# Self-attention's rows are turned once, and the keys' product reads every fourth column

### What is the reference?

```python
def _ln(x, g, b, eps=1e-05):
    m = jnp.mean(x, axis=-1, keepdims=True)
    v = jnp.mean(jnp.square(x - m), axis=-1, keepdims=True)
    return (x - m) / jnp.sqrt(v + eps) * g + b

def _mha(s, t, kv_w, q_w, o_w, o_b, mask):
    kv = s @ kv_w
    k, v = jnp.split(kv, 2, axis=-1)
    q = t @ q_w
    k, v, q = (_heads(k), _heads(v), _heads(q))
    scores = jnp.einsum('bhqd,bhkd->bhqk', q, k) * D ** (-0.5)
    scores = jnp.where(mask[:, None] == 0, jnp.float32(-1000000000.0), scores)
    attn = jax.nn.softmax(scores, axis=-1)
    o = jnp.einsum('bhqk,bhkd->bhqd', attn, v)
    ...
    return o @ o_w + o_b

def step(t, p):
    ...
    tn = _ln(t, norm_g, norm_b)
    t = _mha(tn, tn, skv, sq, sow, sob, tgt_mask) + t      # self-attention
    tn = _ln(t, norm_g, norm_b)
    t = _mha(src, tn, ckv, cq, cow, cob, src_mask) + t     # cross-attention
    tn = _ln(t, pg, pb)
    t = t + (jax.nn.relu(tn @ w1 + b1) @ w2 + b2)
    return (t, None)
```

### What was edited?

The second turn, `ident_blocks` and its one-time copy on GpSimd go away. `sa.tnT` becomes 128 columns wide. The keys' product still has its columns in block order, but now gets them by its access pattern on `sa.tnT`: 32 elements at a step of four float32 (16 bytes), four times, instead of 128 neighbouring ones. Its outputs, the other products and the order of all steps stay as they are.

```diff
--- before.py
+++ after.py
@@ -767,11 +767,8 @@
                 self.z_done, self.turned = sem(f"{name}_z_done"), sem(f"{name}_z_turned")
                 self.tnT_ready, self.tb_ready = sem(f"{name}_tnT_ready"), sem(f"{name}_tb_ready")
 
-        sa, ca, ff = Norm("sa", 2), Norm("ca"), Norm("ff")
-
-
-        ident_blocks = buf("ident_blocks", [S, BLK, S // BLK])
-        tn_rows, tn_blocks = sa.tnT[:, 0:S], sa.tnT[:, S:2 * S]
+        sa, ca, ff = Norm("sa"), Norm("ca"), Norm("ff")
+
 
         const_done, zeros_done, l3_in, loaded = (sem(k) for k in ("const_done", "zeros_done", "l3_loaded", "loaded"))
         sa_mask_set, ca_mask_set, keys_set, vals_set = (sem(k) for k in ("sa_mask_set", "ca_mask_set", "keys_set", "vals_set"))
@@ -1097,8 +1094,6 @@
                         need(st.z_done, k)
                         free(users, name)
                         last = halves(bank[:, 0:S], st.z[:, :], ident[:, :])
-                        if st is sa:
-                            last = halves(bank[:, S:2 * S], st.z[:, :], ident_blocks[:, :, :].rearrange("p j c -> p (j c)"))
                         last.then_inc(st.turned, 1)
 
                     def sa_turn(k):
@@ -1121,19 +1116,19 @@
                         need(sa.tnT_ready, k)
                         need(w_q[i].ready, k)
                         free(pj_users[i], f"query{i}")
-                        project_T(wq, tn_rows, pj[i], i, q_done[i])
+                        project_T(wq, sa.tnT[:, :], pj[i], i, q_done[i])
 
                     def key(i, k):
                         need(sa.tnT_ready, k)
                         need(w_k[i].ready, k)
                         free(pj_users[i], f"key{i}")
-                        project_T(wk, tn_blocks, pj[i], i, k_done[i])
+                        project_T(wk, sa.tnT[:, :].rearrange("p (c j) -> p j c", j=BLK), pj[i], i, k_done[i])
 
                     def value(i, k):
                         need(sa.tnT_ready, k)
                         need(w_v[i].ready, k)
                         free(pj_users[i], f"value{i}")
-                        halves(pj[i][:, :], tn_rows, wv[:, i * 512:(i + 1) * 512]).then_inc(v_done[i], 1)
+                        halves(pj[i][:, :], sa.tnT[:, :], wv[:, i * 512:(i + 1) * 512]).then_inc(v_done[i], 1)
 
                     def ca_query(i, k):
                         need(ca.tnT_ready, k)
@@ -1408,8 +1403,7 @@
                 nc.gpsimd.memset(mhalf[:, :], -0.5).then_inc(zeros_done, 1)
                 for i in range(2):
                     nc.gpsimd.memset(c_probs[i][:, :, :, :], 0.0).then_inc(zeros_done, 1)
-                nc.gpsimd.tensor_copy(ident_blocks[:, :, :], ident[:, :].rearrange("p (c j) -> p j c", j=BLK)).then_inc(zeros_done, 1)
-                pool.wait_ge(zeros_done, 4)
+                pool.wait_ge(zeros_done, 3)
                 pool.sem_inc(const_done, 1)
 
                 def body(n, at):
```

### What did one profiled run look like?

One profiled execution on the slowest core, in us unless ns is written; L12 is line 12 of the kernel. 1 busy time (PEld: TensorE's weight loads), 2 busy tenths in 40 slices (PEclk: granted clock), 3 DMA queues, 4 the chain that ended last, 5 costly groups with the idle time before them and its releaser, 6 DMA issues. The chain is left out here.

```text
span 2244.9 us, 96794 instructions
## 1 busy us (share of the span) xinstructions
PE 2172.3 (97%) x31408; PEld 1836.2 (82%) x31408; DVE 1741.2 (78%) x8634; ACT 1851.1 (82%) x7449; POOL 1425.8 (64%) x2635
## 2 busy tenths in 40 slices
PE   7779999999999999999999999999999999999977
PEld 5657888888888888888888888888888888888856
DVE  3547888888888888888888888888888888888854
ACT  2249888888888888888888888888888888888842
POOL 1236766766766666667667667667667667667641
PEclk9889999999999999999999999999999999999988
DMA  7534444545444545444544444544444554444430
GB/s 168 122 86 105 95 100 105 122 116 126 97 94 105 128 113 124 101 95 101 128 118 120 100 101 96 129 123 115 102 104 93 127 125 116 96 105 98 96 84 19
DMA packets 279576, 241.29 MB, mean 107 GB/s; under 512 B 45052, under 2 KB 271460, under 8 KB 279524
## 3 DMA queue, kind: packets, MB, share of 16 engines
q1 hardware_dynamic: 279444, 240.18, 45.4%
q10 hardware_dynamic: 80, 0.49, 0.1%
HBM read 31.89 MB, written 1.05 MB: 15 GB/s over the span
## 5 line engine op out<-in xcount | busy, mean ns | idle before, releaser
L1464 POOL TENSOR_TENSOR L_probs<-L_probs,L_part 128x512 f32<-128x512 f32 x384 | 395.7, 1041 | 436.6 <-DVE L_part L1590 436.6
L1340 ACT ACTIVATE L_probs<-L_masked,L_least 128x128 f32<-128x128 f32 x1536 | 594.9, 392 | 15.9 <-DVE L_least L1571 3.0
L1340 ACT ACTIVATE L_c_probs<-L_c_masked,L_c_least 128x120 f32<-128x120 f32 x1536 | 582.3, 384 | 1.2 <-DVE L_c_least L1571 1.1
L1464 POOL TENSOR_TENSOR L_c_probs<-L_c_probs,L_c_part 128x480 f32<-128x480 f32 x384 | 382.5, 997 | 7.4 <-DVE L_c_part L1590 3.6
L1571 DVE CUSTOM_DVE_ANT_0 L_masked<-bank,L_sa_mask_now 128x128 f32<-128x128 f32 x1536 | 350.0, 284 | 47.9 <-PE bank L1150 28.1
L1571 DVE CUSTOM_DVE_ANT_0 L_c_masked<-bank,L_ca_mask_now 128x120 f32<-128x120 f32 x1536 | 331.7, 277 | 6.2 <-PE bank L1150 1.0
L1340 ACT ACTIVATION_READ_ACCUMULATOR L_probs<-L_masked,L_least 128x1 f32 x1536 | 294.6, 192 | 0.0
L1340 ACT ACTIVATION_READ_ACCUMULATOR L_c_probs<-L_c_masked,L_c_least 128x1 f32 x1536 | 291.5, 190 | 0.0
L1603 DVE STREAM_TRANSPOSE L_blocks<-L_probs 128x1024 f32<-128x1024 f32 x192 | 237.7, 1238 | 6.2 <-POOL L_probs L1464 6.2
L1603 DVE STREAM_TRANSPOSE L_c_blocks<-L_c_probs 128x1024 f32<-128x1024 f32 x192 | 238.6, 1243 | 3.4 <-POOL L_c_probs L1464 2.0
L1150 PE MATMUL bank<-L_kT,L_qT 64*128 64x128 f32 x3072 | 223.1, 285 | 3.0 <-DVE L_least L1571 3.0
(11 more groups left out here) (167 smaller groups left out, 4430.8 us busy)
## 6 DMA issues: line engine op xcount, KB each, us to landing
L_pT<-L_blocks SPq DMA_DIRECT2D x768, 128.0 KB, 2.7
L_c_pT<-L_c_blocks SPq DMA_DIRECT2D x768, 128.0 KB, 2.7
comb_q<-in_caqT SPq DMA_DIRECT2D x6, 512.0 KB, 3.9
comb_o<-in_L_xattn_ca_ow SPq DMA_DIRECT2D x6, 512.0 KB, 5.5
L_cq<-L_cq_all SPq DMA_DIRECT2D x12, 256.0 KB, 2.9
L_sa_wo<-in_L_xattn_sa_ow SPq DMA_DIRECT2D x6, 512.0 KB, 3.9
L_co<-L_co_all SPq DMA_DIRECT2D x6, 512.0 KB, 3.0
L_w<-in_L_xattn_ff_w SPq DMA_DIRECT2D x12, 256.0 KB, 3.0
```

Source lines behind the costliest of these rows:

```text
L1340: last = nc.scalar.activation(probs[g // 2][:, g % 2 * GH + j, :, 0:w], masked[g % 2][:, j, :].rearrange("q (b c) -> q b c", b=BLK), ACT.E ...
L1464: nc.gpsimd.tensor_tensor(these, these, over, ALU.mult).then_inc(ready[g], 1)
```

### How fast was the old version?

| what | us |
|---|---|
| time, median of 3 runs | 2246.68 (2245.78 to 2248.25) |
| time of the profiled execution | 2246.69 |
| its span | 2244.9 |
| PE (TensorE matmul) busy | 2172.3 (97%) |
| PEld (TensorE weight load) busy | 1836.2 (82%) |
| ACT (ScalarE) busy | 1851.1 (82%) |
| DVE (VectorE) busy | 1741.2 (78%) |
| POOL (GpSimd) busy | 1425.8 (64%) |

### Faster or slower?

Run time went up by 7.3%.

| | before | after |
|---|---|---|
| time, median of 4 runs each | 2246.23 us (2244.99 to 2248.25) | 2408.48 us (2403.0 to 2416.34) |
| profiled execution / its span | 2246.69 / 2244.9 us | 2416.34 / 2414.6 us |
| PE busy | 2172.3 us (97%) | 2341.5 us (97%) |
| mean granted TensorE clock | 0.985 | 0.984 |

The change makes the kernel slower by 162 us: ratio 1.0728, 95% interval 1.0697 to 1.0758.

What follows compares the result with a forecast made beforehand. TensorE was taken to bound the decoder: 2246.7 us, less 21 for the second turn, plus 167 for the keys' strided product, gives 2393 us. It predicted 2390 us, range 2223 to 2402, with 0.75 for slower by over 0.2%.

Steps and rivals of the forecast that it cites:

- TensorE bounds the decoder, so its losses count one for one: Decoder: TensorE busy 42.00 of 42.00 us, ScalarE 37.35; TensorE's changes move the end one for one, other engines' gains nothing.
- The second turn is worth 21 us: Decoder, TensorE: removing the second turn's four matmul records saves 0.22 us per pair, 21 us over 96 pairs.
- The strided product runs at about half its rate, which adds 167 us: Keys' product on TensorE: reading one float32 in each 16 bytes streams at about half rate, adding 167 us over 96 pairs.
- The copy on GpSimd as a guide: GpSimd's identity copy at this step took 38% longer; that slowing on TensorE would add 63 us, ending at 2289 us.
- The strongest way to the other side: Keys' product: TensorE reads one element per 16 bytes at full rate, ending at 2226 us; chance of over 0.2% faster 0.22.

### Why was the prediction right in direction and wrong in size?

**The measured cause.** TensorE streams the turned rows past the keys' weights. It now reads them one float32 in each 16 bytes, and that takes it about twice as long as neighbouring columns: the two blocks of keys' products of a pair (one layer and one batch; sixteen matmul records a block) went from 1.85 to 3.79 us. With that read alone put into the kernel before, the time went from 2246.6 to 2424.3 us, 178 us more; with one turn and the keys still read as neighbours it went to 2224.2 us, 22 us less. Both together are the change, 162 us more (2408.5 us).

**TensorE bounds the decoder, so its losses count one for one: right.** It is busy for 42.00 of 42.00 us at a granted clock of 1.00 both before and after. A loop pass grew by 1.73 us, which times 96 pairs is 166 us; the kernel grew by 162 us. ScalarE's pass into the turned rows shortened from 567 to 449 ns without effect.

**The second turn is worth 21 us: right.** The kernel with one turn and neighbouring columns was 22 us faster than before.

**The strided product runs at about half its rate, which adds 167 us: the mechanism was right and the size too small.** This is the step that failed. The forecast took both blocks of keys of a pair at 0.87 us, 167 us over 96 pairs, and doubled that. Only the block ahead of the cross-attention product takes 0.87 us. The one ahead of the scores' product already took 0.98 us before the change (1018.23 to 1019.21), so the two were 178 us. After the change they took 1.82 and 1.97 us, factors of 2.1 and 2.0. The 1.94 us more per pair are 186 us over 96 pairs where 167 were forecast; 11 of the missing 19 us are the second block's length before, the other 8 a factor of 2.05 in place of 2. By the time of the kernel that has the step alone, the added cost is 178 us. The range's upper end, 2402 us, lay only 9 us above the time of the forecast sum, which left no room for this; it is 6 us below the measured median. The half itself came from no row, only from GpSimd's copy as a lower guide, so that it came so near is in part luck.

**The copy on GpSimd as a guide.** Its copy of the identity, read at a step of 16 bytes, took 399 ns where a plain copy took 290, and the prediction expected TensorE to suffer more than these 38%. It did: 109% on the first block of keys and 101% on the second. The copy gave the direction but not the factor.

**The strongest way to the other side, that the read has reserve, was tested and is wrong at 16 bytes and right at 8.** At a step of two float32 the keys' records took 274 ns and the kernel 2232.4 us (one run), 8 us above that with one turn and neighbouring columns. At a step of four they took 408 ns, and at a step of eight 412 ns and 2411.4 us (one run). The reserve is used up between a step of 8 and of 16 bytes, and nothing worse follows at 32. It does not depend on the two halves of a product, 64 output partitions each, overlapping either: with whole products of 128 output partitions in their place, the eight records of a block took 2.01 us at a step of four and 1.09 us for neighbours.

The Trainium skill's page "Advanced Engine Details and Errata", section "SBUF Cachelines", says that SBUF, the on-chip memory that the turned rows lie in, has 16-byte cachelines and that at least two hits on a line are needed to absorb the access latency. The runs agree with it: two float32 per 16 bytes kept the rate (274 ns), one did not (408 ns).

What stays open is what sets the added time, 0.95 and 0.99 us for the two blocks with halves and 0.92 us with whole products. No run separates the time that an access takes from other costs inside a record.

### What carries over to other kernels?

Where TensorE bounds, a permutation put into the moving operand's access pattern is not free: with float32 a step of 8 bytes was nearly so (8 us here), a step of 16 bytes doubled the product's time (178 us more). A further turn through the identity that leaves the permuted operand as neighbouring columns cost 0.22 us per pair and spared 1.94 us. Price such a pattern per record that reads it: it is paid by all 32 records of a pair, whereas the turn is 4. Read the length of each stretch that is priced: the two blocks of keys have the same records and took 0.87 and 0.98 us.

### What did the runs show of the hardware that was not expected?

- The loss is a threshold and not a slope: records of 273, 274, 408 and 412 ns at steps of one, two, four and eight float32.
- Whole products of 128 output partitions between products of 64 are slower than two halves: with neighbouring columns a block of keys took 1.09 us in place of 0.87, and the kernel 2272.0 us (one run) in place of 2224.2. A block is also longer where a product of another partition split follows: of the two blocks of keys before the change, the one ahead of the scores' product took 0.98 us and the other 0.87. The Trainium skill's page "TensorEngine Tiling (Array Packing)", section "Key Properties", states that changing the tiling mode drains TensorE; the longer blocks at such borders agree, but no run here isolates it.
